# A two-layer graph network: the last stage's down projection with its weights held in the array, and its result turned back

## The edit

The down projection takes a block of `W2` as weights and moves 512 nodes of the hidden layer through it, so that the result comes out turned, with channels on the partitions. ScalarE copies it from its bank to `yT` and adds the bias `b2`; TensorE turns it back with four transposes for each half into a bank of its own (`p_back`), from which VectorE adds the rows. The bias's parts and matmul are gone. TensorE's part `mlp` is cut into three, with the transposes between them; the second half's copy and transposes come one step later.

```diff
-        p_y = [m.ps(f"y{i}", [P, TILES, C]) for i in range(2)]
+        p_y = [m.ps(f"y{i}", [C, GROUP]) for i in range(2)]
+        p_back = [m.ps(f"back{i}", [P, TILES, C]) for i in range(2)]
...
+            def copy_y(g, h):
+                act.wait_ge(s_down, CH * (2 * g + h + 1))
+                if after(g, 1):
+                    act.wait_ge(s_back, 2 * (g - 1) + h + 1)
+                act.activation(yT[:, h, :], p_y[h][:, :], ACT.Identity, bias=b2[:, 0:1]).then_inc(s_yT, 1)
...
-            skewed(act, GM, (columns, 3), (relu_at(0), 3), (relu_at(1), 3), (relu_at(2), 3), (relu_at(3), 3), (roots, 2), (relu_at(4), 3),
+            skewed(act, GM, (columns, 3), (relu_at(0), 3), (copy_second, 4), (relu_at(1), 3), (relu_at(2), 3), (relu_at(3), 3), (roots, 2), (relu_at(4), 3), (copy_first, 3),
...
             def finish(g, slot, h):
-                v.wait_ge(s_down, CH * (2 * g + h + 1))
+                v.wait_ge(s_back, 2 * g + h + 1)
...
-                v.tensor_tensor(result[:, h, :, :], p_y[h][:, :, :], halves(rows[:, slot], h), ALU.add).then_inc(s_result, 1)
+                v.tensor_tensor(result[:, h, :, :], p_back[h][:, :, :], halves(rows[:, slot], h), ALU.add).then_inc(s_result, 1)
...
             def down(g, h, k):
+                if k == 0 and after(g, 1):
+                    pe.wait_ge(s_yT, 2 * (g - 1) + h + 1)
                 pe.wait_ge(s_hidden, CH * (2 * g + h) + k + 1)
-                for j in range(TILES):
-                    last = pe.matmul(p_y[h][:, j, :], hidden[:, k, j * P:(j + 1) * P], w2[:, k, :], start=False, stop=(k == CH - 1 and j == TILES - 1))
-                last.then_inc(s_down, 1)
+                pe.matmul(p_y[h][:, :], w2[:, k, :], hidden[:, k, :], start=(k == 0), stop=(k == CH - 1)).then_inc(s_down, 1)
+
+            def back(g, h):
+                pe.wait_ge(s_yT, 2 * g + h + 1)
+                if after(g, 1):
+                    pe.wait_ge(s_result, 2 * (g - 1) + h + 1)
                 for j in range(TILES):
+                    last = pe.transpose(p_back[h][:, j, :], yT[:, h, j * P:(j + 1) * P], ident[:, :])
+                last.then_inc(s_back, 1)
...
-                    pe.matmul(fold(p_y[h][:, :, :]), ones[:, :], b2_three[:, :], start=True, stop=False)
...
-            skewed(pe, GM, (mlp, 3), (turns, 2), width=4)
+            skewed(pe, GM, (mlp_begin, 3), (back_second, 4), (mlp_middle, 3), (back_first, 3), (mlp_end, 3), (turns, 2), width=4)
```

More of the change, by code:

```diff
@@ L1610, in nodes1 @@
         w2 = m.sb("w2", [P, CH, C])
[L1611 to L1615, removed]
+        b2 = m.sb("b2", [C, 1])
         base = m.sb("base", [P, T2])
@@ L1630, in nodes1 @@
         hidden = m.sb("hidden", [P, CH, GROUP])
+        yT = m.sb("yT", [C, 2, GROUP])
         result = m.sb("result", [P, 2, TILES, C])
@@ L1633, in nodes1 @@
         p_hid = [m.ps(f"hid{i}", [P, GROUP]) for i in range(2)]
-        p_y = [m.ps(f"y{i}", [P, TILES, C]) for i in range(2)]
-        s_weights, s_consts, s_prep, s_ready, s_chain, s_three = (m.sem(n) for n in ("weights", "consts", "prep", "ready", "chain", "three"))
+        p_y = [m.ps(f"y{i}", [C, GROUP]) for i in range(2)]
+        p_back = [m.ps(f"back{i}", [P, TILES, C]) for i in range(2)]
+        s_weights, s_consts, s_prep, s_ready = (m.sem(n) for n in ("weights", "consts", "prep", "ready"))
         s_rows = [m.sem(f"rows{i}") for i in range(4)]
@@ L1642, in nodes1 @@
         s_moment, s_var, s_root, s_scale, s_shift, s_norm = (m.sem(n) for n in ("moment", "var", "root", "scale", "shift", "norm"))
-        s_turn, s_x3T, s_up, s_hidden, s_down, s_result = (m.sem(n) for n in ("turn", "x3T", "up", "hidden", "down", "result"))
+        s_turn, s_x3T, s_up, s_hidden, s_down, s_yT, s_back, s_result = (
+            m.sem(n) for n in ("turn", "x3T", "up", "hidden", "down", "yT", "back", "result"))
         s_issue, s_go = m.sem("issue"), m.sem("go")
@@ L1657, in _ @@
                 (norm[:, 0:1], column(prm["ln2_g"])), (norm[:, 1:2], column(prm["ln2_b"])),
-                (b2_row[:, :], prm["b2"].rearrange("(o n) -> o n", o=1)),
+                (b2[:, :], column(prm["b2"])),
             ):
@@ L1662, in _ @@
                 sp.dma_start(b1_raw[:, k:k + 1], column(prm["b1"][k * P:(k + 1) * P])).then_inc(s_weights, 16)
-            sp.wait_ge(s_ready, 1)
-            for i in range(3):
-                sp.dma_start(b2_three[i:i + 1, :], fold(b2_parts[:, i, :, :])).then_inc(s_three, 16)
             def load(g, slot, turn):
@@ L1696, in _ @@
             pool.memset(base[:, :], INV_E).then_inc(s_consts, 1)
-            pool.wait_ge(s_consts, 2)
+            pool.wait_ge(s_consts, 1)
             def gather(g, slot, turn):
@@ L1742, in relu, with copy_first, copy_second @@
                 act.activation(hidden[:, k, :], p_hid[k % 2][:, :], ACT.Relu, bias=b1[:, k:k + 1]).then_inc(s_hidden, 1)
+            def copy_y(g, h):
[3 more added lines that the diff above has]
+                act.activation(yT[:, h, :], p_y[h][:, :], ACT.Identity, bias=b2[:, 0:1]).then_inc(s_yT, 1)
+            def copy_first(g, slot, turn):
+                copy_y(g, 0)
+            def copy_second(g, slot, turn):
+                copy_y(g, 1)
             def relu_at(i):
@@ L1756, in _ @@
         def _(v):
[L1757 to L1765, removed]
             v.wait_ge(s_weights, 16 * (5 + CH))
@@ L1768, in _ @@
             v.wait_ge(s_prep, 1)
[L1769 to L1774, removed]
+            v.tensor_tensor(b1[:, :], b1_raw[:, :], p_hid[0][:, 0:CH], ALU.add).then_inc(s_ready, 1)
             def logits(g, slot, turn):
@@ L1887, in _ @@
             pe.wait_ge(s_ready, 1)
-            pe.wait_ge(s_three, 48)
             def turns(g, slot, turn):
@@ new lines, in back_first, with back_second, mlp_begin, mlp_middle @@
+            def back_first(g, slot, turn):
+                back(g, 0)
+            def back_second(g, slot, turn):
+                back(g, 1)
+            def mlp_begin(g, slot, turn):
+                pe.wait_ge(s_x3T, 2 * g + 1)
+                up(g, 0, 0)
+                up(g, 0, 1)
+                down(g, 0, 0)
+                up(g, 0, 2)
+            def mlp_middle(g, slot, turn):
+                down(g, 0, 1)
+                up(g, 0, 3)
+                down(g, 0, 2)
+                pe.wait_ge(s_x3T, 2 * g + 2)
+                up(g, 1, 0)
+                down(g, 0, 3)
+                up(g, 1, 1)
+                down(g, 1, 0)
+                up(g, 1, 2)
@@ L1934, in build, with mlp_end @@
+            def mlp_end(g, slot, turn):
+                down(g, 1, 1)
+                up(g, 1, 3)
+                down(g, 1, 2)
+                down(g, 1, 3)
+            skewed(pe, GM, (mlp_begin, 3), (back_second, 4), (mlp_middle, 3), (back_first, 3), (mlp_end, 3), (turns, 2), width=4)
 def build(nc, a, out):
```

## The program it belongs to

```python
x_r = xn @ Wskip + bskip
beta = sigmoid(concatenate([out, x_r, out - x_r], axis=-1) @ Wbeta)
h = beta * x_r + (1.0 - beta) * out
x = x + h
x2 = layer_norm(x, ln2_g, ln2_b)
h2 = relu(x2 @ W1 + b1) @ W2 + b2      # 128 -> 512 -> 128
return x + h2
```

## The kernel as it stood

| | |
|---|---|
| median of 3 runs | 6862.83 us (6850.55 to 6872.97) |
| the profiled execution, its span | 6876.61 us, 6875.3 us |
| TensorE, VectorE, ScalarE, GpSimd busy, whole span | 85%, 75%, 48%, 61% |
| 5800 to 6300 us of the last stage: TensorE busy | 480.89 us of 500 |
| the same: VectorE, ScalarE, GpSimd busy | 287.06, 288.06, 275.12 us |
| the same: granted TensorE clock, transfers' share, rate | 1.00, 0.51, 157 GB/s |
| chain that ended last, within the last stage | gathers 10% of the span, gate 2%, issue 11% |

### Profiler output for the unedited kernel

The page is one execution under the profiler, slowest core; times in us unless marked ns, Lnnn a source line. Parts: engine busy times, 40 slices in busy tenths (PEclk is TensorE's granted clock), DMA queues, the critical chain, the costliest instruction groups (busy, mean ns, idle before and its releaser), DMA issues. The chain is left out here.

```text
span 6875.3 us, 125885 instructions
## 1 busy us (share of the span) xinstructions
PE 5833.0 (85%) x35048; PEld 4400.1 (64%) x35048; DVE 5145.5 (75%) x13391; ACT 3303.7 (48%) x7356; POOL 4163.7 (61%) x4420
## 2 busy tenths in 40 slices
PE   7588888887899999966766779999997999999999
PEld 3377777776778778744444456666665666666666
DVE  7788888887999999977777757777775555555554
ACT  0155555554333333357777743333334555555555
POOL 0166666666755656557777757777755555555553
PEclk9799999999899999965555568998888999999999
DMA  0044444444333333358888853333335544554453
GB/s 5 25 148 151 150 150 146 146 148 148 97 93 93 95 91 95 91 185 299 298 296 299 296 173 101 97 98 95 95 78 154 155 154 154 154 154 155 154 158 119
DMA packets 664431, 996.00 MB, mean 145 GB/s; under 512 B 153871, under 2 KB 256164, under 8 KB 664314
## 3 DMA queue, kind: packets, MB, share of 16 engines
q1 hardware_dynamic: 563962, 787.37, 34.0%
q0 software_dynamic: 100352, 207.33, 12.4%
HBM read 530.31 MB, written 463.98 MB: 145 GB/s over the span
## 5 line engine op out<-in xcount | busy, mean ns | idle before, releaser
L1421 POOL DMA_INDIRECT e_rows<-normed,index x784 | 796.0, 1015 | 325.8 <-issue 235.4
L1907 PEld LDWEIGHTS n_ps_y<-n_w,n_hidden 128*128 128x128 f32 x6272 | 799.2, 191 | 286.9 <-issue 278.6
L1100 POOL DMA_INDIRECT md_mixed<-mixed,last x784 | 757.1, 966 | 301.8 <-issue 246.3
L1704 POOL DMA_INDIRECT n_attended<-attended,last x784 | 763.7, 974 | 231.2 <-issue 230.6
L920 DVE TENSOR_TENSOR e_prod<-e_target,e_ps_aggs 128x2048 f32<-128x2048 f32 x392 | 866.7, 2265 | 1.1 <-issue 1.1
L1907 PE MATMUL n_ps_y<-n_w,n_hidden 128*128 128x128 f32 x6272 | 846.7, 280 | 0.0
L1902 PE MATMUL n_ps_hid<-n_x3T,n_w 128*128 128x512 f32 x1568 | 797.4, 600 | 35.1 <-ACT n_x3T L1736 33.1
L989 PE MATMUL e_ps_sum<-ident,e_prod 128*128 128x128 f32 x6272 | 768.8, 284 | 14.8 <-DVE e_prod L920 11.8
L1742 ACT ACTIVATE n_hidden<-n_ps_hid,n_b 128x512 f32<-128x512 f32 x784 | 537.1, 685 | 473.2 <-PE n_ps_hid L1902 471.8
L989 PEld LDWEIGHTS e_ps_sum<-ident,e_prod 128*128 128x128 f32 x6272 | 737.0, 147 | 37.2 <-DVE e_prod L920 36.3
L858 POOL DMA_INDIRECT e_target<-targets,index x392 | 371.9, 949 | 350.0 <-PE e_ps_sum L989 245.5
(11 more groups left out here) (282 smaller groups left out, 13577.5 us busy)
## 6 DMA issues: line engine op xcount, KB each, us to landing
sources<-tb_source SPq DMA_DIRECT2D x196, 256.0 KB, 2.2
targets<-tb_weight SPq DMA_DIRECT2D x196, 256.0 KB, 2.4
x<-tb_x SPq DMA_DIRECT2D x196, 256.0 KB, 2.9
md_rows<-x SPq DMA_DIRECT2D x196, 256.0 KB, 5.0
x<-md_rows SPq DMA_DIRECT2D x196, 256.0 KB
hidden<-md_hidden SPq DMA_DIRECT2D x196, 256.0 KB
normed<-md_normed SPq DMA_DIRECT2D x196, 256.0 KB
skipped<-md_skipped SPq DMA_DIRECT2D x196, 256.0 KB
```

What stands on the lines that cost most here:

```text
L1100: pool.indirect_dma_start(mixed[:, slot, k, :], None, dram["mixed"], bass.IndirectOffsetOnAxis(ap=last_edge(keep, 2 * g + k // TILES, k % ...
L1421: pool.indirect_dma_start(rows[:, slot, k, :], None, dram["normed"], bass.IndirectOffsetOnAxis(ap=column_of(keep, GE, k // TILES, g, k % T ...
L1704: pool.indirect_dma_start(attended[:, slot, k, :], None, dram["attended"], bass.IndirectOffsetOnAxis(ap=last_edge(keep, 2 * g + k // TILES ...
L1907: last = pe.matmul(p_y[h][:, j, :], hidden[:, k, j * P:(j + 1) * P], w2[:, k, :], start=False, stop=(k == CH - 1 and j == TILES - 1))
```

## Expected

The prediction took the last stage as bound by a loop between GpSimd and the transfers, without TensorE. 98 groups at an unchanged 17.05 us, with start and end about cancelling, gave 6860 us, 8 times in 10 between 6833 and 6898.

## Measured

About level: a run takes 0.25% more time than it did.

| | median | ratio to before, 95% interval |
|---|---|---|
| before | 6860.9 us (6843.36 to 6872.97, 10 runs) | |
| after | 6877.57 us (6867.69 to 6886.07, 10 runs) | 1.0025 [1.0013, 1.0036] |

The change made the kernel slower by about 17 us. One profile of each does not show that: the profiled execution after spans 6868.0 us, before 6875.3. The last stage, from GpSimd's first instruction in it to the end, tells more. It starts at 5150.05 us after and 5168.01 before, behind stages that the change does not touch, and lasts 1717.9 us against 1707.3. So the stage is 10.6 us longer, and the spans differ the other way because of where it began.

What follows compares the result with a forecast made beforehand.

Steps and rivals of the forecast that it cites:

- What binds the stage: Last stage: a loop of GpSimd and transfers sets the pace, GpSimd's work and waits filling 1501 us of 1500, TensorE outside it.
- TensorE's and ScalarE's shares: Last stage: down projection 0.86 us for 0.89, transposes 0.9 us a group, ScalarE's copies 1.4; TensorE's work about equal.
- The start: Start of the last stage: a few microseconds shorter without bias preparation, offset by a copy and a transpose at the end.
- The named way to a slower end: ScalarE's copies before relu and normalisation make TensorE wait; loop 16.3 to 17.4 us, total 6895 us; chance of slower 0.20.
- 98 groups at an unchanged 17.05 us: Last stage: every group keeps its 17.05 us, so no change, 6860 us; chance of within 0.3% 0.64.

## Review

### Why the prediction was right and wrong

The forecast was no change, at 6860 us. Measured was 6877.57 us, 1.0025 times the time before, with an interval [1.0013, 1.0036] that leaves no change out.

**What binds the stage: right.** The forecast said that the stage goes at the pace of GpSimd's gathers, their landing, the logits and the gate, and that TensorE is not in this loop. After the change GpSimd's work and waits still fill 1498 of 1500 us.

**TensorE's and ScalarE's shares: right in size.** A down projection in the new form takes 0.86 us, and four transposes 0.43 to 0.51 us, for 0.86 and 0.45 forecast. The copies took 119.5 us in 88 groups, 1.36 us each group, for 1.4 forecast. TensorE lost its 93.6 us wait for the result and got 268.7 us of waits for relus, off the path.

**The start: wrong in sign, and without weight.** The forecast had the start get shorter by a few microseconds, with the bias's preparation gone. The first gate came 15.73 us after the stage's beginning, against 13.06 before, so 2.7 us later. By the eleventh gate the two were within 0.6 us of each other (181.3 and 180.8).

**The named way to a slower end: wrong.** It let the copies stretch the loop over ScalarE and TensorE past GpSimd's, from 16.3 to 17.4 us, two estimates for which it gave no rows and which no run measured. With all copies and transposes kept and only the counting of the semaphore changed by which VectorE waits for a finished bank, the kernel came back to 1.0008 [0.9999, 1.0017]. That 6877.57 us lies inside the forecast's 6833 to 6898 is luck: its slow side was put on this loop.

**The step that failed** is "98 groups at an unchanged 17.05 us". It took the duration of GpSimd's gathers as a constant, 970 ns each, because no gather waits for anything that the change touches. The main cause of the slower time is that this duration rose to 985 ns. VectorE's program is a loop whose body holds four steps, one group each. In the last of them the third to fifth of a group's eight gathers take 1.04, 1.01 and 1.29 us on the average instead of 0.95 each: 0.46 us in each of the loop's 22 turns, 10 us over the stage, which became 10.6 us longer. They do so because VectorE comes 0.1 us earlier in that step. The change had VectorE wait for 2g + h + 1 halves instead of four times as many blocks, and in that step a register instruction of 45 ns between the shifts and the second half's result is gone.

This was shown both ways. With the changed kernel's bank counted by its transposes, four to a half, and TensorE's and ScalarE's new work left as it was, the register instruction came back, gathers fell to 971 ns and the ratio from 1.0024 to 1.0008 beside it on the same chip, 11.5 us by the medians. With the bank of the kernel before counted by halves instead of blocks, and its matmuls left as they were, the instruction went, gathers rose to 985 ns and the ratio to 1.0016 [1.0007, 1.0025], 9.8 us by the medians.

The trace of the kernel before could have told it: in six groups outside the loop, where this register instruction is not there either, the fifth gather took 1.28 to 1.29 us already.

That the gathers lengthen by a clash with VectorE's blends and inner sums is read from the overlap and from what moved; it was not tested by itself. In the loop's last step the eight blends take 2.20 us and the inner sums 1.31 where the gathers take 0.95 us, and 2.18 and 1.29 where the gathers are longer. It looks as if one side or the other gives way. The Trainium skill, page "SBUF — State Buffer", section "Who interferes with whom", says that a VectorE instruction with two inputs in SBUF contends with a GpSimd instruction that reads SBUF, and that "Issue order, not op shape, decides who blocks." The trace fits this in kind, but does not show it: blend and inner sum have two such inputs, and 0.1 us of phase decided which side took longer. Whether a gather counts as such an instruction, by the row numbers that it reads there, and which of its accesses is held, was not tested.

**Left open:** the 0.0008 that stays with the count by transposes, and by which the kernel before with the count by halves (1.0016) falls short of the change (1.0024). The first has an interval from 0.9999 to 1.0017, so it is not told from nothing. In one profile each, the two kernels counted by transposes have stages of 1712.2 and 1712.6 us against 1707.3 before, with gathers as before. From the last gather's end to the next gate they take 5.25 us a group, from the ninth group on, against 5.22 before; but two profiles of the change itself have 5.21 and 5.25, so one profile cannot tell this either. Holding the first loads back did not help. What the landing depends on was not tried.

### What to carry to other kernels

When one engine's loop sets the pace, ask not only who waits for whom, but who runs beside it: an engine off the path that becomes faster or moves by 0.1 us can lengthen the instructions of the engine that sets the pace, without any wait between them. Look for it by the step of the unrolled loop: here the gathers of three of four steps were equal to 0.01 us, and their whole loss, 10.2 us, lay in the fourth. Look at the groups outside the loop as well: in the kernel before they already had the longer gathers. And a semaphore's count is code too: here counting by ones or by fours decided whether a register instruction stood in the waiting engine's stream.

### What the runs showed of the hardware that was not expected

- One register instruction on VectorE, 45 ns in the trace's list of its line, is worth about 0.1 us between two of its operations (shifts to result 0.20 us with it, 0.11 without); the timeline shows it only as a gap.
- The duration of a 128-row indirect gather on GpSimd depends on VectorE's phase in a repeatable way: the fifth gather of the loop's last step averages 0.95 us in the three traces with the instruction and 1.26 to 1.29 us in the three without, and takes 1.28 to 1.29 us in six groups outside the loop, without it, in all six traces.
- The start of the last stage lay between 5150.05 and 5168.01 us in six profiles, though the stages ahead of it are the same code. That is more than the whole effect; the stage's own length, and many runs, were needed to see it.
